# Attention chunks of 96 and 32 columns at the end, the ends and the repair ahead of the last expert pair, x added where expert outputs are evicted, and layers 1 and 2 in one block

## The diff under test

Four things.

1. `layer(0)` and `layer(1)` stand in one block, without the end of a block and the clearing between them. Layer 1's gathers wait for the landing of all 49 stores of layer 0 (`s_stored`). The semaphores of both are cleared after layer 1.
2. The attention columns are cut into seven chunks of 128, one of 96 and one of 32. The steps of the chunk of 96 stand at pairs 45 and 46, the whole chunk of 32 at pair 47, expert 0. The ends follow in pair 47 (PE's first turn behind down 2 of pair 47, its second behind up 0 of pair 48), and the repair on DVE stands ahead of pair 48's evictions. ACT's exponentials and stores are moved with them.
3. x1 is loaded by SP during the experts, one pair ahead (`load_x1`, two buffers), and added with b2 into the buffer `yst` by an instruction of its own, ahead of the wait for PE; the eviction then adds `yst`. In the mixing x1 is neither loaded nor added: the first of the eight instructions of an even pair is a multiplication, and an odd pair is copied.
4. SP loads the expert outputs of pairs 0 and 1 after the store of pair 48, expert 0, and those of pairs 2 to 8 after all stores of the experts, without a wait for the repair. The ring and other buffers lie elsewhere.

**POOL where layer 0 ends and layer 1 begins**, before: L1022 gathers the nodes' rows, L85 to L88 clear 37 semaphores, L993 is the first gather of layer 1.

The diff, cut to its core:

```diff
@@ on_gpsimd of layer
                 pool.sem_inc(s_c, 4 * U)
+                if s_stored is not None:
+                    pool.wait_ge(s_stored, 16 * PAIRS)
@@ after layer's definition
-        for l in range(2):
-            on_scalar, on_gpsimd, on_tensor, on_vector, on_sync, _ = layer(l)
-            with nc.Block() as block:
...
+        first = layer(0)
+        after = layer(1, first[5])
+        with nc.Block() as block:
...
+            @block.gpsimd
+            def _(pool):
+                first[1](pool)
+                after[1](pool)
...
+        PARTS = (CC,) * 7 + (96, 32)
...
-        begins = [min(LAG * (i + 1), PAIRS - 1) for i in range(NC)]
...
+        i, g = NC - 2, PAIRS - 4
+        scan_at.update({(g, 2): (i, 1), (g, 3): (i, 1), (g + 1, 1): (i, 2), (g + 1, 2): (i, 2), (g + 1, 3): (i, 9)})
+        exps_at[g + 1, 0], keep_at[g + 2, 0] = i, i
+        exps_at[PAIRS - 2, 1], keep_at[PAIRS - 2, 2] = NC - 1, NC - 1
@@ SP
                         sp.wait_ge(s_yc, g * NE + x + 3)
+                        if x == 0 and g + 1 < PAIRS:
+                            load_x1(g + 1)
...
+                        if (g, x) == (PAIRS - 1, 0):
+                            sp.wait_ge(s_run, NC)
+                            load_rows(0)
+                            load_rows(1)
...
-                    sp.dma_start(ring_x[:, r], x1_dram[g * 2 * P:(g * 2 + 2) * P].rearrange("(a p) f -> p a f", p=P)).then_inc(s_x1[r], 16)
-                sp.wait_ge(s_took, NC)
-                for g in range(4):
-                    load_rows(g)
-                sp.wait_ge(s_fixed, 1)
-                for g in range(4, SLOTS):
+                for g in range(2, SLOTS):
                     load_rows(g)
@@ DVE, pair()
-                        dve.wait_ge(s_dn, n + 1)
                         if g >= 1:
                             dve.wait_ge(s_yo[x], 16 * g)
-                        nc.vector.tensor_tensor(yst[:, x], ps[:, 4 + x % 2].rearrange("p (a f) -> p a f", a=2),
-                                                b2[:, x].unsqueeze(1).broadcast_to([P, 2, D]), ALU.add).then_inc(s_yc, 1)
+                        if x == 0:
+                            dve.wait_ge(s_x1[g % 2], 16 * (g // 2 + 1))
+                        link(nc.vector.tensor_tensor(yst[:, x], x1t[:, g % 2], b2[:, x].unsqueeze(1).broadcast_to([P, 2, D]), ALU.add))
+                        dve.wait_ge(s_dn, n + 1)
+                        nc.vector.tensor_tensor(yst[:, x], ps[:, 4 + x % 2].rearrange("p (a f) -> p a f", a=2), yst[:, x],
+                                                ALU.add).then_inc(s_yc, 1)
@@ DVE, between()
-                    if (g, x) == (PAIRS - 2, 3):
+                    if (g, x) == (PAIRS - 2, 0):
                         for _ in steps[-1]:
                             pass
                         ends_of_partitions()
-                    if (g, x) == (PAIRS - 1, 0):
+                    if (g, x) == (PAIRS - 2, 2):
                         scan_ends()
+                    if (g, x) == (PAIRS - 2, 3):
+                        carry_ends()
+                        fix_rows()
@@ DVE, the mixing
-                    dve.wait_ge(s_x1[r], 16 * (g // SLOTS + 1))
...
-                        nc.vector.tensor_tensor(flat2(ring_x[:, r]), ps[:, g // 2 % 4], flat2(ring_x[:, r]),
-                                                ALU.add).then_inc(s_step, 1)
+                        nc.vector.tensor_copy(flat2(ring_x[:, r]), ps[:, g // 2 % 4]).then_inc(s_step, 1)
```

More of the change, by code:

```diff
@@ L1308, in build @@
         CC = P
-        NC = COLS2 // CC
+        PARTS = (CC,) * 7 + (96, 32)
+        NC = len(PARTS)
+        starts = [sum(PARTS[:i]) for i in range(NC)]
+        assert sum(PARTS) == COLS2
+        turns = [(NC + 1 - r) // 2 for r in range(2)]
         at = [0]
@@ L1358, in build @@
-        sums = free[:, 0:NB * CH].rearrange("p (b f) -> p b f", f=CH)
-        o = NB * CH
-        both = free[:, o:o + 2 * NB * NH].rearrange("p (w b h) -> p w b h", w=2, b=NB)
+        o = SLOTS * 2 * D
+        ring_y = [acc[:, o + j * slot:o + (j + 1) * slot] for j in range(2)]
+        ring_y += [work[:, j * slot:(j + 1) * slot] for j in range(4)]
+        free = onehot[:].rearrange("p a u m -> p (a u m)")
+        ring_y += [free[:, j * slot:(j + 1) * slot] for j in range(2)]
+        ring_y.append(acc[:, y0:y0 + slot])
@@ L1361, in build @@
         o += 2 * NB * NH
[L1362 removed]
+        tops = acc[:, o:o + NB * NH].rearrange("p (b h) -> p b h", h=NH)
         o += NB * NH
[L1364 to L1368 removed]
@@ L1369, in build @@
-        diags = [v.rearrange("p (a e n) -> p a e n", a=2, e=NE) for v in diags]
+        own = acc[:, o:o + NB * NH].rearrange("p (b h) -> p b h", h=NH)
+        assert o + NB * NH <= scanned and len(ring_y) == SLOTS and 2 * NE * P <= 3 * KD * D
+        node_rows = acc[:, scanned:scanned + NB * RW].rearrange("p (b f) -> p b f", f=RW)
+        o = scanned + NB * RW
+        sums = acc[:, o:o + NB * CH].rearrange("p (b f) -> p b f", f=CH)
+        o += NB * CH
+        u16 = acc[:, o:o + NB * HE].rearrange("p (b e) -> p b e", b=NB)
@@ L1660, in chunk @@
                 def chunk(i):
-                    h = rows[:, i % 2]
-                    cols = slice(i * CC, (i + 1) * CC)
+                    h = rows[:, i % 2, 0:PARTS[i]]
+                    n = PARTS[i]
+                    cols = slice(starts[i], starts[i] + n)
+                    ze, ee, tp, pk, w, xe = z[:, :, 0:n], e[:, :, 0:n], top[:, :, 1:n + 1], pw[:, 1, :, 0:n], pw[:, 0, :, 0:n], xs[:, :, 0:n]
                     if i == 0:
@@ L1705, in between @@
                         spread(x)
-                    for i in range(NC - 1):
-                        if (g, x) in ((begins[i], 0), (begins[i], 1)) or g == begins[i] + 1 or (g == begins[i] + 2 and x < 3):
+                    if (g, x) in scan_at:
+                        i, count = scan_at[g, x]
+                        for _ in range(count):
                             next(steps[i], None)
-                    for at, count in (((PAIRS - 2, 0), 2), ((PAIRS - 2, 1), 2), ((PAIRS - 2, 2), 3)):
-                        for _ in range(count if (g, x) == at else 0):
-                            next(steps[-1])
-                    if (g, x) == (PAIRS - 2, 3):
+                    if (g, x) == (PAIRS - 2, 0):
                         for _ in steps[-1]:
@@ L1833, in _ @@
                 groups = [route(q) for q in range(len(SPANS))]
-                for x in range(NE):
-                    dve.wait_ge(s_yo[x], 16 * PAIRS)
                 for _ in groups[0]:
```

204 lines of the change are left out of this document (112 added, 92 removed).

## The computation

```python
h = x @ W;  msg = h[src] * norm[:, None];  out = segment_sum(msg, dst) + b      # three times, gelu between
x = x + gnn(layernorm(x))                                                       # "x1" from here on
# on layernorm(x1):
e = leaky_relu(a_src[src] + a_dst[dst], 0.2)
ee = exp(e - segment_max(e, dst)[dst])
agg = segment_sum(h[src] * (ee / segment_sum(ee, dst)[dst]), dst) + b_gat
scores = layernorm(agg).reshape(M, 4, 4).mean(1)
topk_s, topk_i = top_k(scores, 2);  w = softmax(topk_s)
for ei in range(4):
    g = where(topk_i == ei, w, 0).sum(-1)
    out = out + g[..., None] * (gelu(x @ W1[ei] + b1[ei]) @ W2[ei] + b2[ei])
result = x1 + out
```

## Baseline

| | us |
|---|---|
| median of 3 runs (8411.47 to 8415.96) | 8412.31 |
| the profiled execution | 8414.36 |
| its span, first to last instruction | 8412.6 |
| POOL busy | 6083.6 |
| DVE busy | 3537.7 |
| PE busy | 2176.3 |
| ACT busy | 1967.7 |

### Its profile

How to read it: one execution, slowest core, us unless ns; L and a number is a source line. 1 busy time by engine, 2 the same in 40 slices (tenths; PEclk the granted TensorE clock), 3 DMA queues, 4 the chain that set the end, 5 groups by cost and what they waited for, 6 DMA issues and landing times. The chain is left out here.

```text
span 8412.6 us, 48509 instructions
## 1 busy us (share of the span) xinstructions
PE 2176.3 (26%) x10310; PEld 1845.9 (22%) x10310; DVE 3537.7 (42%) x7278; ACT 1967.7 (23%) x3162; POOL 6083.6 (72%) x6330
## 2 busy tenths in 40 slices
PE   1440000000320000000022000000001899999954
PEld 1330000000210000000022000000001788888843
DVE  5676665434433434343444343434344612122235
ACT  1111211222332212121233121212222422222222
POOL 5777777777767777777766777777776777777751
PEclk9999999999965555555566555555555899999977
DMA  5555555666766666666666666666666822222249
GB/s 167 187 193 203 203 201 201 207 211 209 239 203 208 212 207 212 207 213 207 213 226 212 207 213 206 214 205 215 205 215 219 272 71 73 63 66 66 71 122 281
DMA packets 590548, 1583.12 MB, mean 188 GB/s; under 512 B 136680, under 2 KB 377172, under 8 KB 551636
## 3 DMA queue, kind: packets, MB, share of 16 engines
q1 hardware_dynamic: 307092, 896.86, 28.9%
q0 software_dynamic: 281888, 669.59, 27.9%
q10 hardware_dynamic: 1440, 15.48, 0.5%
HBM read 820.50 MB, written 760.96 MB: 188 GB/s over the span
## 5 line engine op out<-in xcount | busy, mean ns | idle before, releaser
L993 POOL DMA_INDIRECT acc<-feature_table,staged_indices x4608 | 4416.8, 959 | 1468.2 <-issue 1351.0
L1128 DVE SCALAR_TENSOR_TENSOR ps<-ps,keep_within_node,acc 128x256 f32<-128x256 f32 x4692 | 2311.7, 493 | 3287.7 <-DMA acc<-feature_table,staged_indices 2765.6
L915 ACT COPY acc<-ps 128x1024 f32<-128x1024 f32 x787 | 796.7, 1012 | 3213.7 <-DVE ps L1128 3211.6
L1416 POOL DMA_INDIRECT acc<-attention_table,idx x1024 | 992.4, 969 | 336.9 <-issue 336.9
L1040 PE MATMUL ps<-work,carry_from_partition 128*128 128x256 f32 x4 | 2.4, 713 | 3949.5 <-ACT work L915 3949.5
L1040 PEld LDWEIGHTS ps<-work,carry_from_partition 128*128 128x128 f32 x4 | 1.0, 309 | 3950.3 <-ACT work L915 3950.3
L915 ACT COPY work<-ps 128x1024 f32<-128x1024 f32 x386 | 390.6, 1012 | 1523.2 <-DVE ps L1128 1523.2
L1497 PE MATMUL ps<-work 128*128 128x256 f32 x3136 | 703.0, 380 | 18.0 <-DVE acc L1649 18.0
L1508 PE MATMUL ps<-work,onehot 128*128 128x256 f32 x3136 | 703.8, 380 | 9.7 <-DMA work<-L_ffn_W_in 9.7
L1497 PEld LDWEIGHTS ps<-work 128*128 128x128 f32 x3136 | 596.9, 190 | 99.8 <-issue 18.4
L1508 PEld LDWEIGHTS ps<-work,onehot 128*128 128x128 f32 x3136 | 597.7, 191 | 91.6 <-issue 9.8
(11 more groups left out here) (356 smaller groups left out, 2859.0 us busy)
## 6 DMA issues: line engine op xcount, KB each, us to landing
unning_features_of_edges<-acc SPq DMA_DIRECT2D x195, 2048.0 KB, 7.7
unning_features_of_edges<-work SPq DMA_DIRECT2D x96, 2048.0 KB, 7.7
acc<-feature_table,staged_indices POOLq DMA_INDIRECT x4608, 2.8
expert_rows<-acc SPq DMA_DIRECT2D x196, 256.0 KB, 2.2
onehot<-feature_table SPq DMA_DIRECT2D x147, 256.0 KB, 4.4
acc<-expert_rows SPq DMA_DIRECT2D x25, 1024.0 KB, 8.1
feature_table<-acc SPq DMA_DIRECT2D x98, 256.0 KB, 3.8
work<-expert_rows SPq DMA_DIRECT2D x24, 1024.0 KB, 7.4
```

The costliest lines, as they stand in the source:

```text
L915: nc.scalar.copy(sums_out[slot][:, 4 * j:4 * j + w].rearrange("p c f -> p (c f)"), ps[:, b:b + 2].rearrange("p a f -> p (a f)")[:, 0:w * D ...
L993: nc.gpsimd.indirect_dma_start(out=rows_in[r][:, k], out_offset=None, in_=table, in_offset=bass.IndirectOffsetOnAxis(ap=staged[:, r, k:k + ...
L1128: nc.vector.scalar_tensor_tensor(state[k % HELD], state[(k - 1) % HELD if k else before], keep1[:, c + k:c + k + 1], rows_in[r][:, k], ALU ...
L1416: nc.gpsimd.indirect_dma_start(out=rows[:, i % 2, c], out_offset=None, in_=gat_table, in_offset=bass.IndirectOffsetOnAxis(ap=idx[1][:, i * ...
```

## A guess before measuring

Bounds: POOL's gathers, the 50.6 us from last chunk to node gathers, and the mixing's bytes. 1.8 + 14.7 + 26 = 42.5 us off the 8412.6 span gave 8370.1, taken as the median; range 8345 to 8396.

## Measured

The kernel now needs 0.54% less time.

The changed kernel takes 8369.54 us (median of 5 runs, 8363.63 to 8374.52) against 8412.31 before: a ratio of 0.9946 (estimated from all runs, so not quite the quotient of the medians), 95% interval 0.9935 to 0.9957. The forecast was 8370. The total came out as forecast, but two of its terms did not. I read the end of the gathers first, then the start of the node gathers, then the rest.

The account below looks back on a forecast made before the run.

Parts of the forecast that it names:

- The seam: Layer boundaries: layer 1's gathers start sooner, moved clearings cost 2.4 us at the other boundary; net 1.8 us off (0 to 4).
- One sign failed: Layer 0 to 1: 0.27 us of issue between the landing of the last store and layer 1's first gather.
- The addition slows POOL: Attention gathers: those starting beside the added two-operand DVE instruction end late, costing 12 us (bounds 0 and 91).
- Rival B: Attention gathers: the added instruction doesn't hold up POOL, so all behind is 12 us earlier; 8358, chance 0.16.
- Chunks, ends and repair: Last attention chunks to repair: node gathers start at 8097.6 instead of 8112.3, 14.7 us off.
- rival E: Ends: ACT's order delays PE and ends 12 us, or slip doubles; node gathers start at 8110; 8384, chance 0.11.
- The last one issued near 8070: Attention gathers: the last is issued near 8070, a sign that would show the forecast holds.
- The forecast's sign of being wrong: Attention gathers: the forecast is wrong if the last one doesn't move or moves by over 20 us.
- The mixing: Final mixing: 40 x1 loads of 0.262 MB fall away on full DMA engines, 26 us off (10 to 35).
- that sign of being wrong: Mixing: the forecast is wrong if the DMA share behind 8240 is under 0.9.
- rival C: Mixing no longer DMA's: DVE's gates, or turn of diagonals, PE and copy, take over; bytes bring 10; 8386, chance 0.16.
- Slower (D): Evictions and gathers fall into step; the addition holds up POOL nearly every time, 0.46 each, 87 us; 8445, chance 0.05.

Follow-up runs that it names:

- without x: Changed kernel without the added instruction (x plus bias) ahead of each eviction, x left out of the result, x1 loads kept: 8359.77 us, ratio 0.9924.
- the square above: Kernel before and changed kernel, each with one and with four counters; first attention gather to first node gather: 1381.2, 1372.3 and 1366.4, 1349.2 us.
- run with one counter: Changed kernel with one semaphore for each of the two attention row buffers, as before, in place of four: 8386.85 us (one run).

## Looking back

### Why the prediction was right, and where it was wrong

- **The seam** (forecast 1.8, bounds 0 to 4): 3.9 earlier at layer 1, 0.9 at layer 2. The clearings that moved took most of it back, as said. The net is within the bounds, but it is also within the spread of layer 2's start (4494.9 to 4498.9 with the same layer code), so 1.8 is not shown. One sign failed: layer 1's first gather starts not 0.27 but some 1.4 us behind the last store's landing (the DMA rate falls to nothing near 2369.8).
- **The addition slows POOL** (forecast 12 us, of chances that gave 9 to 17): without x the gathers are 19.3 us shorter, of which 12.3 lie in gathers that start beside the added instruction itself. Right in kind. The free time of 0.21 us was wrong for it (0.13), so a gather can be late by up to 0.55 and not 0.48, and the longest took 1.48 us, where up to 1.4 was said. The Trainium skill, "SBUF — State Buffer", on which operations take the pair of ports shared with GpSimd, infers that the generation of descriptors isn't held up by a TENSOR_TENSOR with both inputs in SBUF; 986 against 967 ns with and without it says it is. Which step of POOL's is held up, no run shows. Rival B's condition is out by this. Its price of 12 us was about right: without x, A fell by 11.0.
- **Chunks, ends and repair** (forecast 14.7, with the addition's 12 us in it): by the square above 14.8, measured under the same premise, the pauses in place. So rival E, the ends 12 us later, did not come (its time, by its own sum, was 8382.5 and not 8384). Its inner steps hold too: 32.7 us of waiting at pair 45 where 35 was said, 6.2 at pair 47 (run with one counter) where 6 was said, 8.9 us for the chunk of 32 with the tails (8052.30 to 8061.2) where 8.5 was said, 2.6 for the repair's write where 3.2 was said.
- **The step that was missing.** The prediction treated the split of `s_rows` as bookkeeping and gave it no term. It removes the pauses, and they are worth 17.2 us on top of the new order. The row was there to be found: 336.9 us idle over 1024 gathers is 0.33 each, and the common gap is 0.30. The pauses account for 17.2 of the 20.4 us by which the node gathers start earlier than forecast, at 8077.2 and not at 8097.6; the rest is the earlier start of the attention gathers (3.1). "The last one issued near 8070" was wrong by 22 us, for the same reason in the main. The forecast's sign of being wrong, a last gather that does not move or moves by over 20 us, missed this: it moved by 11.0, but to the other side.
- **The mixing** (forecast 26, bounds 10 to 35): 14.6, or 12.4 by the means. The failed step is the price of the bytes. I took what was taken away to be passed on at 346 GB/s with the share staying at 1. The rate fell to 301 GB/s at a share of 0.91, and behind 8240 the share was 0.85: that sign of being wrong (under 0.9) did come. SP issued a load only behind the landing of a store: with the loads issued earlier the rate was 335. The bytes gave 16.6 (the loads put back), and the rest came only when the loads were issued earlier (12.7). That is in part rival C: the mixing is no longer DMA's. But what took over in the main was the queue order on SP, which C did not name. The turn of diagonals, PE and copy, which it did name, held pair 1: diagonals made earlier took another 9.7 off M.
- **The total.** The missed 17.2 us and the 11.4 too many in the mixing have opposite signs. With 1.3 us more at the start of the attention gathers they make the 7 by which the profiled span (8362.9) lies under the sum (8370.1); the profiled execution, 8364.74, is in turn 4.8 under the median of 8369.54. That the median was met to 0.5 us is chance. What the forecast had right is the slow-down and the new order.
- **Slower (D)**: gathers and added instruction do not fall into step; 73 of 189 were hit, where 0.38 by chance gives 72 (and 0.44, which a free time of 0.13 would give, 83).

### What to carry to other kernels

An edit that looks like bookkeeping, such as a semaphore split in four, needs a term as well: divide an engine's idle time by its count and compare it with the common gap, and if the two differ, find the few long gaps before forecasting. A gain that is taken from one limit is worth only what the next one lets through; taking out eight pauses (25 us) brought 9 us in one order, and taking out seven (22 us) brought 17 in another. In a ring, a load should wait for the slot's last reader and not for the landing of a neighbour's store: that alone was worth 12.7 us here. And the spread has to be known by stretch: here the same mixing code differed by up to 7 us from one execution to another, while the gathers' length agreed within 2.3.

### What the runs showed of the hardware

- POOL stands still for 3.1 to 3.9 us, 0.30 of it the common gap, behind the 113th indirect gather in a row that counts up the same semaphore. Series of 32, 64 and 96 show no pause, series of 120 and 128 do, and one gather with another semaphore in between prevents it.
- A gather of 0.94 us that starts while DVE runs the added instruction (two SBUF operands) is late by what is left of it less 0.13 us (0.49 left: 0.37 late; 0.36 left: 0.23 late). One that started before DVE's instruction is not late, nor is one beside an eviction with an operand in PSUM (79 gathers).
- This allowance differs by instruction, at the same size of 128x512: 0.13 us beside L1693, 0.21 beside L1718 and L1733.
- An addition of 128x256 with both operands in SBUF takes 0.39 to 0.43 us against 0.68 for 128x512. Two in a row overlap by 0.08 in the profile, so a pair takes 0.75 us, and halving costs 0.07 us of DVE.
- The DMA engines' busy share is no measure of what they move: 301 GB/s at 0.91, 335 at 0.88, 352 at 1.02.
